# More product buffers, later sums and earlier B rows for GpSimd in a selective-scan kernel

**Trace summary.** One profiled execution on the slowest core, in us unless ns is written; L12 is line 12 of the kernel. 1 busy time (PEld: TensorE's weight loads), 2 busy tenths in 40 slices (PEclk: granted clock), 3 DMA queues, 4 the chain that ended last, 5 costly groups with the idle time before them and its releaser, 6 DMA issues. The chain is left out here.

```text
span 4762.3 us, 52921 instructions
## 1 busy us (share of the span) xinstructions
PE 3832.1 (80%) x15905; PEld 2197.6 (46%) x15905; DVE 4050.7 (85%) x4832; ACT 2637.7 (55%) x3902; POOL 3489.5 (73%) x2980
## 2 busy tenths in 40 slices
PE   8677668787878878888888877788788888888898
PEld 4444344454444544444444544444444444444544
DVE  2779998999889989899889998899888998999910
ACT  2556555665556655665556655576555655565500
POOL 0577787877787778877788787877788778889800
PEclk9789759998999989999899989999899998999999
DMA  4244234463444535454444534445354544545354
GB/s 171 99 137 136 82 104 148 146 194 127 148 150 158 171 111 170 148 175 136 142 154 148 190 127 154 147 165 169 113 166 147 178 140 135 163 149 177 120 166 145
DMA packets 368175, 702.74 MB, mean 148 GB/s; under 512 B 32290, under 2 KB 138930, under 8 KB 367763
## 3 DMA queue, kind: packets, MB, share of 16 engines
q1 hardware_dynamic: 226160, 434.79, 28.2%
q10 hardware_dynamic: 140194, 260.37, 17.1%
q0 software_dynamic: 1536, 4.20, 0.3%
HBM read 573.13 MB, written 126.10 MB: 147 GB/s over the span
## 5 line engine op out<-in xcount | busy, mean ns | idle before, releaser
L618 POOL TENSOR_TENSOR dBx<-u_sb,b_row 128x512 f32<-128x512 f32 x2048 | 2564.7, 1275 | 520.4 <-DVE h_sb L1234 471.0
L1234 DVE TENSOR_TENSOR_SCAN h_sb<-dA_ps,dBx 128x512 f32<-128x512 f32 x2048 | 2450.3, 1210 | 200.0 <-ACT dA_ps L1556 158.9
L1556 ACT ACTIVATE dA_ps<-dt_sb,a_sb 128x512 f32<-128x512 f32 x2048 | 1406.1, 689 | 1244.4 <-DVE h_sb L1234 1219.1
L732 PE MATMUL hT_ps<-ident,h_sb 128*128 128x128 f32 x8192 | 1353.8, 294 | 651.6 <-DVE h_sb L1234 440.7
L732 PEld LDWEIGHTS hT_ps<-ident,h_sb 128*128 128x128 f32 x8192 | 1037.2, 151 | 1695.7 <-DVE h_sb L1234 743.0
L1055 DVE SCALAR_TENSOR_TENSOR y_acc<-hT_ps,c_now,y_acc 128x512 f32<-128x512 f32 x1472 | 1073.3, 729 | 138.6 <-PE hT_ps L732 133.4
L783 PE MATMUL f_ps<-w_ring,y_ring 128*128 128x512 f32 x2048 | 1064.6, 612 | 0.0
L558 POOL TENSOR_TENSOR y_acc<-y_acc,y_part 128x512 f32<-128x512 f32 x448 | 570.1, 1273 | 351.5 <-ACT y_part L1380 332.1
L817 PE MATMUL f_ps<-w_ring,h2nT 128*128 128x512 f32 x1024 | 544.7, 625 | 23.0 <-DVE res L1107 23.0
L882 PE MATMUL m_ps<-lowT,m_ring 128*128 128x512 f32 x704 | 374.3, 658 | 86.5 <-DVE cz L1121 51.6
L783 PEld LDWEIGHTS f_ps<-w_ring,y_ring 128*128 128x128 f32 x2048 | 331.0, 198 | 61.2 <-issue 61.2
(11 more groups left out here) (171 smaller groups left out, 2844.7 us busy)
## 6 DMA issues: line engine op xcount, KB each, us to landing
b_row<-b_rows ACTq DMA_DIRECT2D x512, 256.0 KB, 3.6
w_ring<-w_o SPq DMA_DIRECT2D x256, 512.0 KB, 4.4
y_ring<-y_spill SPq DMA_DIRECT2D x256, 256.0 KB, 4.7
w_ring<-w_f SPq DMA_DIRECT2D x128, 512.0 KB, 4.2
m_ring<-m_in SPq DMA_DIRECT2D x256, 128.0 KB, 3.8
u_sb<-xc_spill SPq DMA_DIRECT2D x32, 1024.0 KB, 7.2
silu_z_spill<-z_st ACTq DMA_DIRECT2D x64, 512.0 KB, 3.2
xcg<-xc_spill SPq DMA_DIRECT2D x32, 1024.0 KB, 7.6
```

The source lines that it names most:

```text
L618: nc.gpsimd.tensor_tensor(dBx[:, i, :], u_sb[:, g % 2, i, :], b_row[:, s % 4, :], ALU.mult) \
L732: mm = nc.tensor.transpose(hT_ps[:, tb % 2, i * P:(i + 1) * P], h_sb[:, s % 2, i, tb * P:(tb + 1) * P], ident[:, :])
L1234: nc.vector.tensor_tensor_scan(h_sb[:, s % 2, i, :], dA_ps[:, i % 2, :], dBx[:, i, :], 0.0, ALU.mult, ALU.add).then_inc(scan_done, 1)
L1556: nc.scalar.activation(dA_ps[:, i % 2, :], dt_sb[:, g % 2, i, :], ACT.Exp, scale=a_sb[:, 4 * g + i, n:n + 1]).then_inc(exp_done, 1)
```

**Starting point.**

| What | Value |
|---|---|
| median of three runs | 4748.59 us |
| the profiled execution, its own time | 4764.11 us |
| its span in the profile | 4762.3 us |
| VectorE (DVE) busy | 4050.7 us (85%) |
| TensorE (PE) busy | 3832.1 us (80%) |
| GpSimd (POOL) busy | 3489.5 us (73%) |
| ScalarE (ACT) busy | 2637.7 us (55%) |

**Reference program.**

```python
def step(h, inp):
    x_t, dt_t, B_t, C_t = inp
    dA = jnp.exp(dt_t[..., None] * A)
    dBx = dt_t[..., None] * B_t[:, None, :] * x_t[..., None]
    h = dA * h + dBx
    y = jnp.einsum('bdn,bn->bd', h, C_t)
    return (h, y)
...
y = (ys + D_param[None, :, None] * xc) * jax.nn.silu(z)
return jnp.einsum('bdl,hd->blh', y, out_proj_w)
```

**Patch.**

`dBx` gets six buffers instead of four, used in rotation over all products. GpSimd adds the block-3 part of step S-3 in step S, where it added that of step S-2, except that the part of state 14 is still added two steps behind; `y_part` gets two buffers for that, and ScalarE's wait for the sum moves by one. ScalarE issues the load of a B row three steps ahead instead of two; `b_row` keeps its four buffers.

```diff
+NX = 6
...
-        dBx = sb("dBx", [P, GT, L])
+        dBx = sb("dBx", [P, NX, L])
-        y_part = sb("y_part", [P, GT * P])
+        y_part = sb("y_part", [P, 2, GT * P])
...
+            def add_parts(S):
+
+                if (S - 3) % 16 != 14:
+                    add_part(S - 3)
+                if (S - 2) % 16 == 14:
+                    add_part(S - 2)
...
                         if i == 3:
-                            add_part(S - 2)
-                        ge(pool, scan_done, 4 * (S - 1) + i + 1)
-                        nc.gpsimd.tensor_tensor(dBx[:, i, :], u_sb[:, g % 2, i, :], b_row[:, s % 4, :], ALU.mult) \
+                            add_parts(S)
+                        ge(pool, scan_done, 4 * S + i + 1 - NX)
+                        nc.gpsimd.tensor_tensor(dBx[:, (4 * S + i) % NX, :], u_sb[:, g % 2, i, :], b_row[:, s % 4, :], ALU.mult) \
...
-                    ge(act, part_added, pool_count(S - 1) + 1)
+                    ge(act, part_added, pool_count(S) if n == 1 else pool_count(S - 1))
...
-                if s + 2 < STEPS:
+                if s + 3 < STEPS:
                     if it.scan:
-                        b_broadcast(it.b, s + 2)
+                        b_broadcast(it.b, s + 3)
                 elif it.ahead:
-                    b_broadcast(it.b + 1, s + 2 - STEPS)
+                    b_broadcast(it.b + 1, s + 3 - STEPS)
...
             b_broadcast(0, 1)
+            b_broadcast(0, 2)
```

More of the change, by code:

```diff
@@ L557, in add_part @@
                     pool.wait_ge(part_added, pool_count(S - 1) + 1)
-                nc.gpsimd.tensor_tensor(y_acc[:, tb, :], y_acc[:, tb, :], y_part[:, :], ALU.add).then_inc(part_added, 1)
+                nc.gpsimd.tensor_tensor(y_acc[:, tb, :], y_acc[:, tb, :], y_part[:, S % 2, :], ALU.add).then_inc(part_added, 1)
+            def add_parts(S):
[3 more added lines that the diff above has]
+                    add_part(S - 2)
             steps_taken = [0]
@@ L1233, in step @@
                             ge(dve, hT_ready, 4 * (S - 1))
-                        nc.vector.tensor_tensor_scan(h_sb[:, s % 2, i, :], dA_ps[:, i % 2, :], dBx[:, i, :], 0.0,
+                        nc.vector.tensor_tensor_scan(h_sb[:, s % 2, i, :], dA_ps[:, i % 2, :], dBx[:, (4 * S + i) % NX, :], 0.0,
                                                      ALU.mult, ALU.add).then_inc(scan_done, 1)
@@ L1377, in scale_part @@
                 else:
-                    ge(act, part_added, pool_count(S - 1) + 1)
+                    ge(act, part_added, pool_count(S) if n == 1 else pool_count(S - 1))
                 act.wait_ge(hT_ready, 4 * S + tb + 1)
-                nc.scalar.activation(y_acc[:, tb, :] if n == 0 else y_part[:, :], hT_ps[:, tb % 2, :], ACT.Copy,
+                nc.scalar.activation(y_acc[:, tb, :] if n == 0 else y_part[:, S % 2, :], hT_ps[:, tb % 2, :], ACT.Copy,
                                      scale=c_now[:, tb, n:n + 1]).then_inc(part_scaled, 1)
```

**Effect.** Faster: a run takes 1.3% less time than it did.

The changed kernel took 4691.76 us (median of four, 4678.71 to 4693.72) against 4749.34 us: 57.6 us less, ratio 0.9872, 95% interval 0.9856 to 0.9889. The forecast was 4700 us, so the time came as forecast. The path to it was partly another one.

What follows compares the result with a forecast made beforehand. VectorE was taken to bound the kernel. Of some 90 us of scan waits put down to GpSimd (80 plus 10.9), 55% or 50 us is saved: 4749 - 50 = 4699, predicted as 4700 us, range 4655 to 4745.

Steps and rivals of the forecast that it cites:

- VectorE bounds the kernel, and the gain is what GpSimd makes it lose: Between start and tail VectorE, busy 459.66 of 500 us, sets the time; the change wins only idle time GpSimd causes.
- Half of the 158.9 us put down to ScalarE is really GpSimd's: Of the scans' 200.0 us of waits, 158.9 are listed under ScalarE; 80 of these were given to GpSimd, plus 10.9.
- the one stall: Scan at 2513.70 us, after 1.34 us of waiting: its Exp had ended, GpSimd's product was late behind 2.49 us of products.
- which stays: The scan waits beyond GpSimd's some 90 us: lateness of ScalarE or TensorE that the change would not remove.
- I take 55% of the 90 us as saved: Of some 90 us of scan waits given to GpSimd, the change saves 50 us.
- The lead grows by two products: GpSimd's lead over the scans grows by about 2 x 1.21 us or more; at state 0 it falls back to four.
- Not the two pairs together: The larger lead covers one 2.49 us pair of u_sb products, not both pairs of steps 13 and 15.
- The sum of step S-2 would hold a fifth or sixth buffer back: That sum needs ScalarE to be in step S; GpSimd's 332.1 us wait for y_part would keep extra buffers from use.
- The earlier B rows only remove waits on loads: Fetching B rows three steps ahead adds no instruction and only removes waits on loads; no size given.
- The strongest way to the other side, the doubled sum at state 0: It delays one product per group by 1.27 us, 32 times: 4789 us at most; chance of slower by over 0.2% 0.07.

**Why the prediction was right, and where its reasons were off.**

**The main cause.** The change saved 57.6 us (4749.34 to 4691.76) because GpSimd works further ahead of VectorE: 4.67 finished products in the mean where there were 2.49. Each of the three parts is needed for that. With the block-3 sums back at two steps behind, and the rest of the change in place, the kernel took 4770.86 us; with four buffers instead of six 4760.33 us; with the B rows fetched two steps ahead 4745.76 us, each beside 4752.66 us for the kernel before. What each would do alone was not run. Each part lifts one of three limits of the same lead, and when one stays it takes over: GpSimd then waited 748.8 us for the block-3 part, 860.7 us for scans, or 738.9 us for B rows.

**VectorE bounds the kernel, and the gain is what GpSimd makes it lose: right.** Scans and products take the same 1211 and 1274 ns as before, the wait before the scans fell by 47.7 us (200.0 to 152.3), and VectorE's busy time by 13.7 us more (4050.7 to 4037.0), in the main because small VectorE instructions that GpSimd holds up lasted shorter: those into tile `bc_sq`, most of them in step 47, by 18.9 us in all, while the router's lasted 8.6 us longer. What the prediction didn't have is that a stall also costs through TensorE's clock: where a scan came late in step 5, TensorE was idle for 2.7 us and then at half of its clock for 3.4 us, and the next step took up to 0.8 us longer.

**"Half of the 158.9 us put down to ScalarE is really GpSimd's": wrong in its size and its kind.** The reading of the one stall was right: the Exp had ended, the product came last. But it was carried over to all 154 waits from one. Counted for every scan, the product was last before 24.3 us of the 200, in 20 waits (17.5 us of it among the 158.9), where the prediction put 90; and this nearly vanished (2.7 us). The rest was not all lateness "which stays": the waits in which ScalarE's Exp was last fell from 157.9 to 134.1 us, and 11.0 us of that came by way of GpSimd. In step 5 of a batch ScalarE stood still for up to 2.9 us until GpSimd had refined a root (a reciprocal square root for the layer norm), its Exp came late, and a scan waited 1.57 us; GpSimd now reaches the root before ScalarE asks (21.5 us of such waits fell to 1.5), and step 5 is 12.4 us shorter over the batches. Moving that root alone one step earlier in the kernel before took step 5 down by the same 12.4 us and the kernel by 25 us (interval 14 to 33). So there "for ScalarE" was true in the trace, and GpSimd was behind ScalarE.

**"I take 55% of the 90 us as saved": the product of two wrong factors, close by luck.** The waits for late products went almost fully, 21.6 of 24.3 us; the first factor was nearly four times too large and the second too small. Stalls of the kind that the prediction read are worth these 21.6 us; that 50 us came close to 57.6 is luck, since the root, the small products of step 47 and the clock, none of which it has, made up the rest.

**"The lead grows by two products": right.** It grew from 2.49 to 4.67 in the mean, and it is shortest at state 0 (2.61 in the mean of that state's scans, 5.24 at its highest), as the prediction said. "Not the two pairs together" was too careful: before the first scan of step 16, behind both pairs, no product came late any more, where 12.8 us had been waited.

**What the prediction left out: VectorE's own short instructions.** In step 47 three small products with both inputs in SBUF lasted 7.2 us while GpSimd ran one instruction behind another, and 3.8 us with the change, although GpSimd ran without a break there too; step 47 is 20.2 us shorter over the batches. These times stand under busy, and no list of waits held them. How much of the 57.6 us hangs on them is not settled: with the products left out of both kernels these still stand 60.5 us apart in the medians (4714.65 and 4654.16), while in step 47 the change is worth 20.2 us with the products and 12.3 without. The 8 us between are what they can be given; without this delay the short lead of the kernel before shows as late products in the same place (24.3 us of scan waits became 36.8).

**"The sum of step S-2 would hold a fifth or sixth buffer back": right, and stronger than said.** With the old sums and six buffers GpSimd waited 748.8 us for the block-3 part and 41.9 us for buffers. The prediction didn't foresee that such a kernel would be slower than before, by 18 us: there the first small product of step 47 lasted 9.4 us instead of 6.9.

**"The earlier B rows only remove waits on loads": this step failed.** It gave the rows no share of the gain, and in the kernel before GpSimd did wait only 45.9 us for them. Four buffers hid the rows: a product that may start earlier needs its row earlier. With six buffers and the rows at two steps ahead GpSimd waited 738.9 us for them, and the kernel took 4745.76 us: about 50 us of the gain hang on this line.

**The strongest way to the other side, the doubled sum at state 0: it exists, but the change as a whole outruns it.** In step 16, where the two sums stand together, the fourth product came late with the rows two steps ahead and with four buffers. TensorE then stood idle for 2.6 to 3.05 us, its clock was at half for 3.4 us in all seven later batches, and the step took 13.0 to 13.7 us instead of 10.99. With the whole change TensorE was idle for 1.67 us, the clock stayed full and the step took 10.96 us, no longer than before. The changed kernel reaches the pair early enough: in the batch looked at, the three products before it began 3.5 us before the step's first scan and not 1.4 us.

**What to carry to other kernels.**

When a helper engine is to run further ahead, list everything that ties it to the engine ahead or behind (buffers, a step's side job, the load of its inputs) and loosen all of it together: here any two of three parts gave nothing clear of noise (4745.76 against 4752.66 us) or cost 8 and 18 us. A wait that is small today (45.9 us for rows) can be the next limit, so size it for the new lead. And take no share of a wait's total from one instance: for each consumer compare the ends of its two producers, look also for busy instructions that last several times their shortest time, and compare the granted clock before calling one step longer than another.

**What the runs showed of the hardware.**

A VectorE `TENSOR_TENSOR` with two SBUF inputs waits for GpSimd. One of 128x256 elements took 0.43 us with GpSimd idle, 6.94 us in the kernel before and 9.39 us with six buffers and the old sums; the products of 128x64 elements took 0.21 us, or 1.28 to 1.30 us when GpSimd instructions ran beside them. VectorE's scans and `SCALAR_TENSOR_TENSOR` with a PSUM input kept 1.17 to 1.23 us and 0.71 to 0.75 us beside the same GpSimd instructions. The Trainium skill, "SBUF — State Buffer", section "Who interferes with whom", states that a VectorE instruction with two SBUF inputs contends with a GpSimd instruction that reads SBUF, and one with at most one SBUF input outside the two-port modes does not: the traces agree. By the same section of the Trainium skill the later of the two waits until the first has finished. Here it waited longer than that: from 2239.40 to 2246.05 us GpSimd ended one instruction and went through five more, and the VectorE product got in only when they stopped. In the changed kernel it got in after the GpSimd instruction that was under way in five of seven batches (1.41 to 1.43 us), though GpSimd went on without a break, and in one it was held through three more (4.59 us). What lets it in at one boundary and not at another was not tried.

TensorE's granted clock had two levels in these traces, and it fell after idle time in some places and not in others. In step 16, idle for 1.67 us (changed kernel), it stayed full in all seven later batches; idle for 2.03 us (kernel before), it fell in three of seven; idle for 2.6 to 3.05 us (four buffers, and rows two steps ahead), in all seven. In step 5, idle for 2.7 us, it fell in six of six batches of the kernel before, and with the old sums and six buffers in four of six. What decides where the same idle time has both outcomes was not tried.
